# Order of the first loads, PSUM banks of the set-up, and the lead of the context transposes in an attention and feed-forward kernel

**Trace summary.** One profiled execution on the slowest core, in us unless ns is written; L12 is line 12 of the kernel. 1 busy time (PEld: TensorE's weight loads), 2 busy tenths in 40 slices (PEclk: granted clock), 3 DMA queues, 4 the chain that ended last, 5 costly groups with the idle time before them and its releaser, 6 DMA issues.

```text
span 659.2 us, 9811 instructions
## 1 busy us (share of the span) xinstructions
PE 634.8 (96%) x3114; PEld 512.9 (78%) x3116; DVE 424.8 (64%) x928; ACT 339.4 (51%) x700; POOL 294.4 (45%) x260
## 2 busy tenths in 40 slices
PE   6989999999999979999999999999999999999997
PEld 4767788788878767887887888788788788788774
DVE  5883616677668477378368458548638647737855
ACT  3464423333333377467458448538637737735831
POOL 2430102211216178268358448539628727834800
PEclk9999999999999979999999999999999999999999
DMA  8303001312100210110102011011022012001301
GB/s 303 113 0 128 1 0 65 128 64 95 64 32 1 92 37 1 64 54 11 64 0 64 16 48 64 0 64 64 0 64 64 0 64 64 0 0 34 63 1 65
DMA packets 22220, 33.84 MB, mean 51 GB/s; under 512 B 5824, under 2 KB 6000, under 8 KB 22200
## 3 DMA queue, kind: packets, MB, share of 16 engines
q1 hardware_dynamic: 22192, 33.59, 15.7%
q10 hardware_dynamic: 8, 0.00, 0.0%
HBM read 32.53 MB, written 1.05 MB: 51 GB/s over the span
## 4 chain that ended last, share of the span: by engine, by line
PE 65%; issue 15%; DVE 7%; ACT 6%; POOL 5%; DMA 1%; POOLq 0%; DVEq 0%; ACTq 0%
PE bank L307 18%; PE bank L308 18%; PE bank L309 18%; PE bank L765 6%; POOL prob L452 3%; POOL wq_lo L443 2%; ACT prob L1147 2%; ACT probT_hi L1156 1%; ACT wo_hi L1126 1%; PE bank L578 1%; DVE o_lo L1553 1%; DVE probT_lo L1542 1%; DVE neg_max L1530 1%; DVE stats L1267 1%; POOL x L486 1%
## 5 line engine op out<-in xcount | busy, mean ns | idle before, releaser
L452 POOL TENSOR_TENSOR prob<-prob,exp_inv 128x512 f32<-128x512 f32 x128 | 133.4, 1043 | 95.8 <-DVE exp_inv L1537 95.2
L1147 ACT ACTIVATE prob<-bank,neg_bias 128x512 f32<-128x512 f32 x128 | 88.9, 694 | 70.5 <-DVE neg_bias L1532 69.9
L1542 DVE TENSOR_TENSOR probT_lo<-bank,probT_hi 128x512 fp32r<-128x512 f32 x128 | 87.8, 686 | 19.7 <-ACT probT_hi L1156 17.5
L1530 DVE TENSOR_REDUCE neg_max<-bank 128x1 f32<-128x512 f32 x128 | 87.6, 685 | 2.7 <-PE bank L309 0.5
L1156 ACT CAST probT_hi<-bank 128x512 fp32r<-128x512 f32 x128 | 75.1, 587 | 19.3 <-PE bank L765 17.1
L765 PEld LDWEIGHTS bank<-ident,prob 128*128 128x128 f32 x512 | 64.2, 142 | 25.3 <-POOL prob L452 9.3
L765 PE MATMUL bank<-ident,prob 128*128 128x128 f32 x512 | 78.6, 277 | 5.4 <-POOL prob L452 4.6
L307 PE MATMUL bank<-probT_hi,v_hi 128*128 128x512 f32 x128 | 58.1, 454 | 3.2 <-DVE probT_lo L1542 3.2
L1524 DVE SCALAR_TENSOR_TENSOR q_lo<-bank,bias_q,q_hi 128x512 fp32r<-128x512 f32 x32 | 24.0, 751 | 55.8 <-ACT q_hi L1132 55.8
L1132 ACT ACTIVATE q_hi<-bank,bias_q 128x512 fp32r<-128x512 f32 x32 | 22.1, 689 | 62.5 <-PE bank L309 50.8
L432 POOL TENSOR_TENSOR w_lo<-w_raw,w_hi 128x1024 fp32r<-128x1024 f32 x7 | 16.7, 2385 | 82.6 <-ACT w_hi L1092 82.6
(11 more groups left out here) (199 smaller groups left out, 1419.9 us busy)
## 6 DMA issues: line engine op xcount, KB each, us to landing
wq_raw<-in_L_xattn_Wq_dram SPq DMA_DIRECT2D x32, 256.0 KB, 3.3
wo_raw<-in_L_xattn_Wo_dram SPq DMA_DIRECT2D x32, 256.0 KB, 3.1
w_raw<-in_L_ffn_w_dram SPq DMA_DIRECT2D x7, 512.0 KB, 3.4
w_raw<-in_L_ffn_w2t_dram SPq DMA_DIRECT2D x7, 512.0 KB, 3.5
wk_raw<-in_L_xattn_Wkv_dram SPq DMA_DIRECT2D x2, 1024.0 KB, 9.2
ctx_raw<-in_ctx_dram SPq DMA_DIRECT2D x2, 512.0 KB, 5.3
wv_raw<-in_L_xattn_Wkv_dram SPq DMA_DIRECT2D x4, 256.0 KB, 6.0
x<-in_x_dram SPq DMA_DIRECT2D x2, 512.0 KB, 8.5
```

Of the source, the lines that this page charges most:

```text
L452: nc.gpsimd.tensor_tensor(prob[:, u % 4, :], prob[:, u % 4, :], exp_inv[:, u:u + 1].to_broadcast([P, CTX]), ALU.mult).then_inc(prob_made, 1)
L1147: nc.scalar.activation(prob[:, u % 4, :], s_bank(u), ACT.Exp, bias=neg_bias[:, u:u + 1], scale=SCALE, accum_out=exp_sum[:, u:u + 1]).then_ ...
L1530: nc.vector.tensor_reduce(neg_max[:, u:u + 1], s_bank(u), AX_X, ALU.max, negate=True).then_inc(nb_made, 1)
L1542: nc.vector.tensor_tensor(probT[quad % 2][1][:, :, j * P:(j + 1) * P], bank[2 + u % 2][:, :].rearrange("p (m n) -> p m n", m=MT), probT[qu ...
```

**Old kernel.**

- median of three runs: 660.29 us (657.98 to 660.82)
- profiled execution, own time: 661.02 us
- its span: 659.2 us
- TensorE matmul busy: 634.8 us, 96%
- VectorE / ScalarE / GpSimd busy: 64% / 51% / 45%
- TensorE busy in 5 to 10, 10 to 40, 40 to 45, 45 to 50 us: 2.91, 29.61, 3.90, 3.62 us
- mean granted clock of 45 to 50 us: 0.73
- mean granted clock of the span: 0.992

**Task.**

```python
def fake_quant(x, scale, zp):
    q = jnp.clip(jnp.round(x / scale + zp), 0.0, 255.0)
    return (q - zp) * scale

x = x + jnp.matmul(fake_quant(layernorm(x), s1, z1), fake_quant(ctx, s2, z2))
# feed-forward 1: inter = layernorm(x) @ c1.T @ c2.T (c1 16 x 512, c2 1792 x 16), the argmax of each
# block of 32 picks rows of w1 and w2: x = x + relu(w1_g . xn) @ w2_g
k, v = split(ctx @ Wkv + bkv)                      # 8 key/value heads of 128, 32 query heads
attn = softmax(einsum(q, k) / sqrt(128))           # q = layernorm(x) @ Wq + bq
x = x + einsum(attn, v) @ Wo + bo
# feed-forward 2: top-1 of 8 experts, rank 16 each
```

**Patch.** The first context load is split in two of 256 KB, with the second behind two of the four value-weight loads. Value projections 0 to 7 take banks 0, 1, 6, 7 in turn; the four c2 pieces take banks 4, 5, 6, 7, with a wait for the values to be read, and the quantised products, which use the same banks, wait for the pieces. Context tile 1 is turned inside value projection 0, tile i + 2 ahead of value projection i. ScalarE and VectorE take the first value weights ahead of context tile 0 and the others right behind it.

```diff
--- before.py
+++ after.py
@@ -39,8 +39,10 @@
 HIGH_WO_LAST, LOW_WO_LAST = (8, 9, 10, 12), (9, 10, 12, 13)
 
 
+
 SETUP = (("ctx", 0), ("ctx", 1), ("ctx", 2), ("ctx", 3), ("ctx", 4), ("ctx", 5), ("ctx", 6), ("ctx", 7), ("bias",), ("c1",),
          ("c2", 0), ("c2", 1), ("c2", 2), ("c2", 3), ("xq", 0), ("xq", 1), ("col", 0), ("xq", 2), ("xq", 3), ("col", 1))
+SETUP_BANKS = (2, 3, 2, 3, 2, 3, 2, 3, 2, 3, 4, 5, 6, 7, 2, 3, 2, 3, 2, 3)
 
 BY_VECTOR = ("ctx", "c1", "c2")
 
@@ -48,11 +50,11 @@
 
 KV = tuple([("v", 0, i) for i in range(NM)] + [("k", g, b) for g in range(4) for b in range(BATCH)] +
            [("v", 1, i) for i in range(NM)] + [("k", g, b) for g in range(4, 8) for b in range(BATCH)])
-KV_BANKS = (0, 1) * 12 + (5, 6, 7, 4) + (0, 1, 2, 3)
+KV_BANKS = (0, 1, 6, 7) * 2 + (0, 1) * 8 + (5, 6, 7, 4) + (0, 1, 2, 3)
 
 KV_SPLIT = NM + BATCH
 
-CTX_LOADS = ((0, 2), (2, 4), (4, 8))
+CTX_LOADS = ((0, 1), (1, 2), (2, 4), (4, 8))
 LAST_DOWN = ((0, 1, 2), (3,))
 NR = INTER // P
 C2_PIECES = -(-NR // 4)
@@ -266,13 +268,17 @@
                 done += 2 * len(tiles)
 
         def setup_bank(n):
-            return bank[2 + n % 2][:, :]
+            return bank[SETUP_BANKS[n]][:, :]
 
         def freed_by(n):
 
             by_vector = SETUP[n][0] in BY_VECTOR
             count = sum((job[0] in BY_VECTOR) == by_vector for job in SETUP[:n + 1])
             return (setup_low if by_vector else setup_read), count
+
+        def last_of(banks, n):
+
+            return max((m for m in range(n) if banks[m] == banks[n]), default=None)
 
         def kv_bank(n):
             return bank[KV_BANKS[n]][:, :]
@@ -320,10 +326,12 @@
             ctx_tiles(0)
             for kk in range(KD):
                 sp.dma_start(wv_raw[:, kk, :], wkv_cols[:, kk, NKV * HDIM:NKV * HDIM + 512]).then_inc(ld_wv[kk], 16)
-            ctx_tiles(1)
+                if kk == 1:
+                    ctx_tiles(1)
+            ctx_tiles(2)
             for b in range(BATCH):
                 sp.dma_start(x[:, 2 * b:2 * b + 2, :], x_rows[:, 2 * b:2 * b + 2, :]).then_inc(ld_x[b], 16)
-            ctx_tiles(2)
+            ctx_tiles(3)
             sp.dma_start(wk_raw[:, :, :], wkv_cols[:, :, 0:512]).then_inc(ld_wk, 16)
 
             sp.wait_ge(rep_clear, 1)
@@ -493,9 +501,9 @@
         def _(pe):
             def setup_job(*job):
                 n = SETUP.index(job)
-                if n >= 2:
-
-                    pe.wait_ge(*freed_by(n - 2))
+                if last_of(SETUP_BANKS, n) is not None:
+
+                    pe.wait_ge(*freed_by(last_of(SETUP_BANKS, n)))
                 to, kind = setup_bank(n), job[0]
                 if kind == "ctx":
                     i = job[1]
@@ -512,6 +520,10 @@
                     for kk in range(KD):
                         ins = nc.tensor.transpose(to[:, kk * P:(kk + 1) * P], c1_rep[:, kk * P:(kk + 1) * P], ident[:, :])
                 elif kind == "c2":
+                    if job[1] == 0:
+
+                        pe.wait_ge(kv_read, NM)
+                        pe.wait_ge(kv_low, NM)
                     pe.wait_ge(c2_spread, 4)
                     for i in range(4 * job[1], min(4 * job[1] + 4, INTER // P)):
                         ins = nc.tensor.transpose(to[:, (i % 4) * P:(i % 4 + 1) * P],
@@ -527,24 +539,30 @@
                 ins.then_inc(setup_made, 1)
 
             def quantised_product(t):
+
                 pe.wait_ge(*freed_by(SETUP.index(("xq", t))))
+                pe.wait_ge(*freed_by(SETUP.index(("c2", t))))
                 pe.wait_ge(ctx_quant, MT * (t // 2 + 1))
                 for kk in range(MT):
                     ins = nc.tensor.matmul(bank[4 + t][:, :], xqT[:, kk, t * P:(t + 1) * P],
                                            ctx_q[:, t // 2 * MT + kk, :], start=(kk == 0), stop=(kk == MT - 1))
                 ins.then_inc(ab_made, 1)
 
-            def project(*job):
+            def project(*job, between=None):
 
                 n = KV.index(job)
-                if 2 <= n < 24:
-                    pe.wait_ge(kv_read, n - 1)
-                    if n - 2 < KV_SPLIT:
-                        pe.wait_ge(kv_low, n - 1)
+                if n < 24 and last_of(KV_BANKS, n) is not None:
+
+                    m = last_of(KV_BANKS, n)
+                    pe.wait_ge(kv_read, m + 1)
+                    if m < KV_SPLIT:
+                        pe.wait_ge(kv_low, m + 1)
                 if job[0] == "v":
                     half, i = job[1:]
                     pe.wait_ge(setup_low, i + 1)
                     for kk in range(KD):
+                        if kk == 1 and between is not None:
+                            between()
                         if half == 0:
                             pe.wait_ge(wv_lo, kk + 1)
                         elif kk == 0:
@@ -653,12 +671,14 @@
 
             pe.wait_ge(pool_const, 2)
             setup_job("ctx", 0)
-            setup_job("ctx", 1)
+            project("v", 0, 0, between=lambda: setup_job("ctx", 1))
             pe.wait_ge(scal_spread, 1)
             nc.tensor.transpose(bank[4][:, 0:4], scal_rows[:, :], ident[0:4, 0:4]).then_inc(scal_turned, 1)
-            for i in range(NM):
-                if 1 <= i < NM - 1:
-                    setup_job("ctx", i + 1)
+
+            setup_job("ctx", 2)
+            for i in range(1, NM):
+                if i + 2 < NM:
+                    setup_job("ctx", i + 2)
                 if i == NM - 1:
                     setup_job("bias")
                 project("v", 0, i)
@@ -946,8 +966,8 @@
                 nc.scalar.copy(ctxT[0][:, :, i * P:(i + 1) * P],
                                setup_bank(i).rearrange("p (k n) -> p k n", k=KD)).then_inc(ctx_hi, 1)
 
-            def value_weights_high(half):
-                for kk in range(KD):
+            def value_weights_high(half, steps=range(KD)):
+                for kk in steps:
                     if half == 0:
                         act.wait_ge(ld_wv[kk], 16)
                     elif kk == 0:
@@ -1020,18 +1040,19 @@
                 nc.scalar.copy(w1T[0][:, 2 * part:2 * part + 2, :],
                                w1_bank(c, part).rearrange("p (k n) -> p k n", k=2)).then_inc(w1T_hi, 1)
 
+            value_weights_high(0, range(1))
             context_high(0)
+            value_weights_high(0, range(1, KD))
             context_high(1)
-            value_weights_high(0)
+            context_high(2)
             evacuate("v", 0, 0)
             for i in range(1, NM - 2):
-                context_high(i + 1)
+                context_high(i + 2)
                 evacuate("v", 0, i)
                 if i == 2:
                     root(0)
                 if i in (3, 4):
                     key_weights_high(i - 3)
-            context_high(NM - 1)
             evacuate("v", 0, NM - 2)
             setup_done("bias")
             act.wait_ge(rep_clear, 2)
@@ -1377,14 +1398,15 @@
             note(nc.vector.memset(neg_lo_c[32:64, :], -1.0))
             note(nc.vector.memset(neg_lo_c[96:128, :], -1.0))
 
+            value_weights_low(0)
+            context_low(0)
+            for kk in range(1, KD):
+                value_weights_low(kk)
             dve.wait_ge(ld_scal, 64)
             nc.vector.tensor_copy(scal_rows[:, :], scal_in[:, 0:1].to_broadcast([4, P])).then_inc(scal_spread, 1)
-            context_low(0)
             context_low(1)
             dve.wait_ge(scal_turned, 1)
             link(nc.vector.tensor_copy(scal[:, :], bank[4][:, 0:4]))
-            for kk in range(KD):
-                value_weights_low(kk)
             note(nc.vector.reciprocal(derived[:, 0:2], scal[:, 0:2]))
             note(nc.vector.tensor_tensor(derived[:, 2:3], scal[:, 0:1], scal[:, 1:2], ALU.mult))
             note(nc.vector.tensor_scalar(derived[:, 3:5], scal[:, 2:4], CENTRE, None, ALU.subtract))
```

**Effect.** The edit saved 0.58% of the run time.

| | before | changed |
|---|---|---|
| median | 660.76 us of 6 runs (657.98 to 661.12) | 656.00 us of 6 runs (655.11 to 657.39) |
| ratio | | 0.9942, 95% interval 0.9921 to 0.9963 |
| profiled execution, own time | 661.02 us | 655.88 us |
| its span | 659.2 us | 654.1 us |
| TensorE matmul busy | 634.8 us | 631.4 us |

The changed kernel is faster by 4.8 us in the medians, by 4.1 us in the means (656.17 against 660.30); the ratio of the table is nearer to that of the means, because some executions of the kernel before are shorter than the rest. The two profiled executions lie 5.1 us apart. TensorE's busy time fell by 3.4 us though it has the same instructions (the trace of before lacks 2 matmul records): the same products ran faster.

What follows compares the result with a forecast made beforehand. The prediction took TensorE to set the pace around the change, losing time in the opening and around 44 to 52 us. It summed 0.5 + 0.3 + 3.1 = 3.9 us, hence 656.4 us, range 653.8 to 659.6.

Steps and rivals of the forecast that it cites:

- The opening, 0.5 us: Before the value stage: first product 0.5 to 1 us earlier, tile 1's transposes take half back; 0.5 us counted.
- Two tiles of lead, 0.3 us: Value stage: turning context tiles two ahead removes some 0.3 us of small TensorE waits.
- The middle, 3.1 us: Around 44 to 52 us: c2 pieces wait for nobody, key projections wait only for k_lo; 3.1 us won.
- the subtraction: Middle: key projection (1, 1) starts at 49.0 us where it started at 52.06, so 3.1 us are won.
- More than a third of it by the clock not falling: Middle: more than a third of the 3.1 us comes from TensorE's clock not falling.
- The lead should carry to the end: Behind the middle: TensorE stays full up to 100 us, VectorE has pauses, so the time won should last to the end.
- The way to the other side: Opening and middle: late weights and tile 1 cost 5.5 us, 1 us stalls drop the clock, 1.5 us come back; 664 us.

**Why the prediction was right, and where its terms were off.**

The main cause of the measured 4.8 us is the four banks for the c2 pieces: put alone into the kernel before they gave 656.87 us against 660.42, and undone in the changed kernel they cost 2.3 us. More than half of what they bring is TensorE's clock: with the c2 wait kept and merely filled with unread products (products whose results nothing reads) the kernel before took 658.11 us, 2.3 of these 3.6 us less (by the means 1.7 of 2.8; the intervals of the two overlap, so the share is rough). With the clock kept up in both kernels by such fillings, 2.6 us are left between them (657.96 against 655.36). Their profiled executions have 1.3 us of that by the end of the value stage (36.77 against 35.46 us), 1.2 us in shorter waits behind it, and nothing from attention on.

Names used below: the c1 transposes mark the end of the value stage; key projection (1, 0) is that of head 1, batch 0; k_lo is the low part of a key, written by VectorE, which frees the bank.

**"656.4 us, range 653.8 to 659.6, faster."** 656.00 us. Right in direction, and in the time within half a microsecond, which is in part luck. The change was 4.8 us where 3.9 were summed, and the 3.9 were taken off 660.29, the median of three runs, which is 660.76 with six. Of the 5.1 us between the two profiled executions, opening and lead have 1.0, the middle 2.7 and attention 1.4, against 0.8, 3.1 and nothing in the sum.

**The opening, 0.5 us: half a first load and the weights first start the first product 0.5 to 1 us earlier, and the transposes of tile 1 take part back.** The first product started 1.27 us earlier (8.46 to 7.19), more than forecast, but by what the runs show almost all of it was taken back, not half. Inside the first value projection TensorE waited 0.64 us for tile 1 to land and 0.38 us for the second weights, and the transposes of tile 1 took 0.77 us (8.76 to 9.53). In the one trace with the new opening and without the lead the value stage ended at 36.47 us; the mean of the four traces with the old opening is 36.56. By the times too, the changed kernel without the lead (656.54 us) and the kernel before with the c2 banks alone (656.87 us) have the same ratio, 0.9957. So this term was mis-sized: about 0.1 us, where 0.5 was counted; the new loads were not tried alone, and the openings differ by 1 us from execution to execution.

**Two tiles of lead, 0.3 us.** The waits were the right ones, the size was too low. With the lead alone undone, idle times of 0.19 and 0.18 us are back in the value stage, and four value banks do not remove them. But the first product behind four transposes then starts 0.79 and 0.78 us behind them, where 0.36 us is usual: a loss of 0.85 us for the two. Whether the lead with two banks would have done the same was not tried. Opening and lead together brought 1.0 us at the end of the value stage in the two profiled executions; over four traces with the old opening and three with the new one and the lead the means are 36.56 and 35.72 us, 0.85 us apart. That the sum of the two terms, 0.8 us, is near this is luck: one was too large by about what the other was too small.

**The middle, 3.1 us: c2 pieces wait for nobody, the next key projections start right behind the two k_lo.** The mechanism held to 0.1 us: they started at 44.08 and 48.18 us, behind k_lo ends at 43.98 and 48.08, with waits of 0.73 and 0.90 us. The size was 2.7 us (15.18 us from the c1 transposes to key projection (1, 1), 12.50 after). The failing step is the subtraction: 52.06 us is a start as the chain of waits gives it, 49.0 the end of a k_lo from the timeline. The timeline has that projection at 51.87, and a start is 0.1 us behind what releases it; 51.87 - 49.1 = 2.8. The line of the kernel before:

```profile
51.87 0.48 PE L307 MATMUL bank<-ctxT_hi,wk_hi 128*128 128x512 f32 x1
```

**"More than a third of it by the clock not falling."** Understated: 1.6 of 2.7 us. Projection (1, 0) took 4.43 us before and 2.81 after, on the same instructions. The prediction also took the fall for certain. With the c2 banks alone undone in the changed kernel the same waits of 1.73 and 0.36 us came back and the clock stayed at 1.00 in the profiled execution. The Trainium skill, in "TensorE: Matmul & The Clock Gate", section "What's actually happening", says that the gate judges the recent activity of the array in a way that does not start with the kernel, so that the moment of a switch varies from run to run. The runs are in line with this, with 15 of 51 executions of the kernel before near 658.0 us and 36 near 660.5; that it is this fall which the 15 lack is not shown, as none of them was profiled.

**"The lead should carry to the end."** It was carried without loss (3.7 us at both 48 and 225 us), but the step missed what the start of attention adds. There TensorE waits 3.7 us for GpSimd's scaled exponentials (which stand behind ScalarE's wait for the next query weights), and in the profiled execution of the kernel before the clock was down for 6.9 us behind it, in that of the changed one for 3.4 us. From there to the end they took 427.6 and 426.2 us: 1.4 of the 5.1 us between the two. The prediction had nothing for it, and part of it looks like chance. Why the low stretch was shorter in the changed kernel stays open: it was 3.4 us in the profiles of all other kernels that kept this wait, one each. But of the 23 runs of three kernels whose c2 pieces have the four banks (the changed one, the same without the lead, and the kernel before with these banks alone), six have a mean clock of 0.994 and took 657.3 to 658.7 us, 1.8 to 2.0 us over the other runs of their kernels (medians), so the changed kernel too can have a longer low stretch. With the attention wait of the changed kernel filled none of six runs did.

**The way to the other side, a stuttering opening that keeps the clock down and stalls of 1 us that let it fall.** The waits for tile 1 and for late weights came (0.64 and 0.38 us), what should follow did not. The first full-speed product started at 12.26 us against 13.23, and the later waits of 0.73 and 0.90 us left the clock at 1.00.

The banks were a question of order, not of room: banks 6 and 7 lay unused in the kernel before while TensorE waited for banks 2 and 3. "Perfetto Trace Analysis" of the Trainium skill, section "Matmuls", advises to rotate independent groups through different PSUM banks so that the evacuation of one overlaps the next; the trace agrees, with the 1.73 us wait gone.

**What to carry to other kernels.**

A wait of the bounding engine has two prices: its length (here 1.1 us of wait alone in the middle), and the products behind it if the clock falls (1.6 us); count both, and give the second a chance, not a certainty. Filling a wait with unread products separates the two in one run. A low clock costs little where another engine holds the chain anyway (0.1 to 0.4 us for 3.4 us at the start of attention). An earlier first product is worth only what is left of it at the end of the stage (here about 0.1 of 1.27 us, by one trace). And when two marks are subtracted, take both from one view.

**What the runs showed of the hardware that was not expected.**

- One kernel can have two times. The kernel before took 657.6 to 658.6 us or 660.1 to 661.3 us, and nothing between, in 51 executions. In the changed kernel two of six runs, with a mean clock of 0.994 instead of 0.997, took 657.3 to 657.4 us against 655.1 to 656.1; where the clock fell there no trace shows. With the attention wait filled all six runs of that kernel lie within 654.6 to 656.0 us, with a mean clock of 1.000, so it was probably behind that wait.
- Time at the lower level came in like pieces in the profiles: 3.4 us in the middle, 3.4 us at the start of attention in five kernels, 6.9 us there in one.
- The opening ran at the lower speed without the granted clock showing it. Products of 128x512 started 0.43 us apart up to 12.9 us in the kernel before, where later ones come every 0.23 us, and the granted clock of these stretches reads 1.00. With the old opening, the first full-speed product started at 13.23, 11.47, 14.02 and 13.28 us in four traces, with the first product at 8.4 to 8.6 us in all. That alone moves the end of the value stage by up to 1.0 us (35.88 to 36.91), as much as opening and lead together bring.
- An idle time can be printed too small. Behind four transposes a product starts 0.36 us after their start, before their record ends; with a printed idle time of 0.19 us it started 0.79 us after it, a loss of 0.43 us.
- The releaser that a view names can be wrong by one instruction: ScalarE for waits that VectorE's k_lo ended, and a v_lo that the program did not ask for in place of ctxT_lo, with the lead undone.
